# One timeline for embedding and attention in a vision-transformer layer with routed experts

**Profile.** How to read it: one execution, slowest core, us unless ns; L and a number is a source line. 1 busy time by engine, 2 the same in 40 slices (tenths; PEclk the granted TensorE clock), 3 DMA queues, 4 the chain that set the end, 5 groups by cost and what they waited for, 6 DMA issues and landing times. The chain is left out here.

```text
span 685.6 us, 13012 instructions
## 1 busy us (share of the span) xinstructions
PE 562.4 (82%) x3869; PEld 389.6 (57%) x3869; DVE 405.1 (59%) x1140; ACT 315.2 (46%) x564; POOL 177.9 (26%) x200
## 2 busy tenths in 40 slices
PE   1989998769878889797778877631999999999992
PEld 1989987423323443243333433320899898989982
DVE  5555455666758667666757661320477677677731
ACT  2143442335757546556557637310443544444350
POOL 0263533210110115011500222452020331233033
PEclk9999999856989968999899989955999999999997
DMA  8766557430131112311231000043343654472222
GB/s 264 192 212 210 205 184 241 149 122 1 49 94 49 33 48 90 89 40 44 77 93 47 31 10 24 31 133 113 107 140 85 160 153 141 90 175 34 54 32 31
DMA packets 49138, 69.83 MB, mean 102 GB/s; under 512 B 7608, under 2 KB 32915, under 8 KB 49104
## 3 DMA queue, kind: packets, MB, share of 16 engines
q1 hardware_dynamic: 38064, 53.13, 25.5%
q0 software_dynamic: 6288, 7.77, 6.4%
q10 hardware_dynamic: 4752, 8.52, 3.4%
HBM read 46.10 MB, written 23.72 MB: 102 GB/s over the span
## 5 line engine op out<-in xcount | busy, mean ns | idle before, releaser
L289 DVE CUSTOM_DVE_ANT_0 masked<-bank,rel 128x512 bf16<-128x512 f32 x256 | 167.0, 688 | 77.5 <-PE bank L280 70.1
L958 ACT ACTIVATE probs<-bank 128x512 f32<-128x512 f32 x256 | 138.7, 594 | 106.5 <-PE bank L866 105.3
L280 PE MATMUL bank<-stacks 54*128 54x512 f32 x256 | 72.0, 559 | 42.2 <-DVE top_score L289 33.6
L1437 POOL DMA_INDIRECT out_dram<-given,taken x32 | 50.5, 1579 | 161.9 <-DVE given L1383 154.6
L280 PEld LDWEIGHTS bank<-stacks 54*128 54x128 f32 x256 | 26.5, 203 | 110.9 <-DVE top_score L289 79.3
L1330 ACT ACTIVATE act_raw<-bank,b1T 128x512 f32<-128x512 f32 x64 | 43.7, 688 | 78.4 <-PE bank L181 56.6
L1370 DVE TENSOR_TENSOR hidden<-act_raw,hidden 128x512 fp32r<-128x512 f32 x64 | 44.1, 691 | 59.0 <-ACT hidden L1338 59.0
L879 PE MATMUL bank<-probs,v_aug 128*32 128x512 f32 x512 | 75.8, 669 | 0.1
L866 PE MATMUL bank<-stacks 56*128 56x512 f32 x256 | 69.0, 530 | 0.0
L1142 POOL TENSOR_TENSOR m_rows<-m_raw,m_rows 4x512 fp32r<-4x512 f32 x16 | 20.2, 1265 | 141.6 <-ACT m_raw L949 141.6
L862 PE MATMUL bank<-rel_fold,ident_fold 64*128 64x128 bf16 x512 | 42.8, 241 | 4.1 <-ACT probs L958 3.1
(11 more groups left out here) (166 smaller groups left out, 1206.6 us busy)
## 6 DMA issues: line engine op xcount, KB each, us to landing
stacks<-parts SPq DMA_DIRECT2D x192, 64.0 KB, 2.1
x_tiles_in<-in_x_dram SPq DMA_DIRECT2D x16, 512.0 KB, 5.4
parts<-qk_part ACTq DMA_DIRECT2D x32, 256.0 KB, 2.3
w_raw_even<-in_L_ffn_W_dram SPq DMA_DIRECT2D x6, 1024.0 KB, 7.4
x_tiles_in<-in_L_ffn_W_dram SPq DMA_DIRECT2D x5, 1024.0 KB, 4.9
h_and_ln<-in_L_ffn_W_dram SPq DMA_DIRECT2D x5, 1024.0 KB, 7.4
slots<-empty SPq DMA_DIRECT2D x8, 520.0 KB, 6.5
taken<-slots SPq DMA_DIRECT2D x8, 520.0 KB, 3.7
```

What stands on the lines that cost most here:

```text
L280: pe.matmul(psS[(k + side) % 3][:, :], q_stack[deep, g, pair, t * P:(t + 1) * P], k_stack[deep, g, pair, :], start=True, stop=True).then_i ...
L289: dve.tensor_tensor_reduce(masked[k % 3][:, :], psS[k % 3][:, :], rel[:, first:first + T], 1.0, LOWEST, ALU.add, ALU.max, top_score[g % 2] ...
L958: act.activation(probs[n // GH % 2][:, hd, n % 2, :], psP[(2 * k + i) % 3][:, :], ACT.Exp, scale=slope[g * GH + hd]).then_inc(p_done.sem, 1)
L1437: pool.indirect_dma_start(out=out[:, :], out_offset=bass.IndirectOffsetOnAxis(ap=taken[i][:, s, TOKEN:TOKEN + 1].bitcast(U32), axis=0), in ...
```

**Old kernel.**

| | before |
|---|---|
| measured time, median of three | 684.63 us |
| the profiled execution: its own time, its span | 687.42 us, 685.6 us |
| mean granted clock of TensorE, share of full speed | 0.909 |
| PE busy in the span | 562.4 us (82%) |
| DVE, ACT, POOL busy in the span | 405.1, 315.2, 177.9 us |
| the experts' first load of rows starts at | 472.73 us |

**Computes.**

```python
h = einsum('bhid,oi,od->bho', x, weighted_sum, weight)          # x: 4 x 512 x 256 x 4
q, k, v = split(layernorm(h) @ W_qkv + b_qkv, 3)                # 16 heads of 16
scores = einsum('bhtd,bhsd->bhts', q, k) / 4 + slope[h] * min(s - t, 0)
h = h + (softmax(scores) @ v) @ W_proj + b_proj
xf = layernorm(h)                                               # 2048 rows of 256
topv, topi = top_k(xf @ Wr + br, 2); gates = softmax(topv)
# each expert takes its first 512 tokens in order: 256 -> 1024 (gelu) -> 256, times the gate
out = h + scatter_add(gate * expert(xf[taken]))
```

**Modification.** The loops and the three lists of steps are replaced by one list that is written out for all batches and shared by all engines. It counts time in slots, one for each two heads by 128 keys of scores (32 in a batch). A batch's embedding lies in the slots -45 to -12 before its own attention, so that the embedding of batch b+1 falls among the slots of batch b's attention; only batch 0 has its embedding alone. In each slot every engine's work stands in the order: ACT's copies for the embedding, a pair of maxima and a pair of scores, second operations of DVE and POOL, further products on PE. The maxima run 13 slots (26 tiles) ahead, as before. The banks are divided anew: two for maxima, two for scores, one for the heads' sums, and three for all else. The embedding's copy to `h_in` moves from DVE to ACT, its normalisation from DVE to POOL, the attention's normalisation from ACT to POOL, the stores of queries and keys from ACT's queue to SP's; one buffer of transposed `x` takes the place of two. The experts' stage is not touched.

```diff
-LEAD = 26
-MIDDLE = 16
+QK = (0, 2, 1, 3)
...
+def timeline():
+    act_first, core, second, products = {}, {}, {}, {}
...
+    for n in range(2 * NT):
+        put(products, 2 * n - 45, "turn_x", n)
+        put(act_first, 2 * n - 44, "x_high", n)
+        put(second, 2 * n - 44, "x_low", n)
+        put(products, 2 * n - 42, "embed", n)
+    for t in range(NT):
+        put(act_first, 4 * t - 39, "h_copy", t)
+        put(second, 4 * t - 39, "stats", t)
+        put(second, 4 * t - 38, "normal", t)
+    for n in range(2):
+        put(products, 2 * n - 26, "turn_ln", n)
+        put(second if n == 0 else act_first, 2 * n - 25, "ln_high", n)
+        put(second, n - 24, "ln_low", n)
+        put(products, 2 * n - 14, "value", n)
+        put(second, 2 * n - 13, "value_out", n)
+    for j in range(4):
+        put(products, 2 * j - 22, "qk", j)
+        put(act_first, 2 * j - 21, "qk_out", j)
+        put(second, 2 * j - 21, "qk_low", j)
+        put(second, 2 * j - 20, "store", j)
+    for g, (load, copy) in enumerate(((-17, -10), (-9, -9), (-6, -3), (1, 5))):
+        put(second, load, "load", g)
+        put(second, copy, "copy_v", g)
+        put(products, 8 * g - 5, "rows", g)
+        put(act_first, 8 * g - 4, "rows_out", g)
+        put(second, 8 * g - 4, "rows_low", g)
+        put(second, 8 * g + 12, "heads_out", g)
+        put(products, 8 * g + 13, "heads", g)
+        put(second, 8 * g + 14, "y", g)
+    for p in range(NA // 2):
+        put(core, p - 13, "max", p)
+    for u in range(NU):
+        put(core, u, "scores", u)
+    for n in range(4 * NG):
+        put(products, 2 * n + 5, "values", n)
+    for at, what, n in ((38, "turn_y", 0), (38, "turn_y", 1), (40, "project", 0), (41, "project", 1),
+                        (45, "turn_rows", 0), (46, "turn_rows", 1), (47, "route", 0), (49, "rank", 0)):
+        put(products, at, what, n)
...
+def all_steps():
+    steps = []
+    slots = timeline()
+    for at in range(-45, NU * (NB - 1) + 51):
+        for slot in slots:
+            found = [(what, n, b) for b in range(NB) for what, n in slot.get(at - NU * b, ())]
+            steps += sorted(found, key=lambda item: ORDER[item[0]])
+    return steps
...
-        psS = bank[0:3]
...
-        psO, psP, psM = bank[3], bank[4:7], bank[7]
+        psS, psP, psO, psM, psX, psY = bank[0:2], bank[2:4], bank[4], bank[5], bank[6], bank[7]
...
+                    elif what == "max":
...
+                        pe.wait_ge(s_done.sem, s_done.at(b, 2 * n - 1))
+                        for side in range(2):
+                            deep = slice(side * SIDE, side * SIDE + MROW)
+                            pe.matmul(psS[side][:, :], q_stack[deep, g, pair, t * P:(t + 1) * P],
+                                      k_stack[deep, g, pair, :], start=True, stop=True).then_inc(s_full.sem, 1)
+                    elif what == "scores":
...
+                                if turn == 0:
+                                    pe.wait_ge(p_done.sem, p_done.at(b, 2 * n + side - 2))
+                                pe.matmul(psP[side][:, s * P:(s + 1) * P], ident_fold[half, turn, :],
+                                          rel_fold[half, turn, :], start=(turn == 0), stop=(turn == 1))
```

More of the change, by code:

```diff
@@ L83, in at @@
         return batch * self.credit + (self.credit + self.by * (event + 1))
[L86 to L94, removed]
-    steps = []
[L96 to L101, removed]
-    return steps
@@ L105, in attention_steps @@
[L105 to L152, removed]
@@ L155, in attention_begin, with put @@
[L155 to L174, removed]
+def timeline():
+    act_first, core, second, products = {}, {}, {}, {}
+    def put(slot, at, what, n=0):
+        slot.setdefault(at, []).append((what, n))
+    for n in range(2 * NT):
[36 more added lines that the diff above has]
+        put(products, at, what, n)
+    for at, what, n in ((39, "y_out", 0), (39, "y_out", 1), (46, "rows_copy", 0), (47, "rows_copy", 1),
+                        (50, "gap", 0)):
+        put(act_first, at, what, n)
+    for at, what, n in ((41, "sum", 0), (42, "sum", 1), (42, "moments", 0), (43, "moments", 1), (43, "norm", 0),
+                        (44, "norm", 1), (48, "logits", 0), (49, "choose", 0), (50, "gates", 0), (50, "place", 0)):
+        put(second, at, what, n)
+    return act_first, core, second, products
@@ new lines @@
+ORDER = {what: i for i, what in enumerate((
+    "max", "scores", "rows", "heads", "turn_y", "values", "turn_x", "embed", "turn_ln", "qk", "value", "turn_rows",
+    "project", "route", "rank", "x_high", "x_low", "h_copy", "rows_out", "rows_low", "y_out", "rows_copy", "gap",
+    "qk_out", "heads_out", "ln_high", "ln_low", "y", "value_out", "stats", "normal", "sum", "moments", "norm",
+    "logits", "choose", "gates", "place", "qk_low", "copy_v", "store", "load"))}
+def all_steps():
+    steps = []
+    slots = timeline()
[3 more added lines that the diff above has]
+            steps += sorted(found, key=lambda item: ORDER[item[0]])
+    return steps
@@ L227, in tower, with load_weights @@
         w2_first = [quarter[:, 2 + i, :].rearrange("p (k n) -> p k n", n=C) for i in range(2)]
+        w_loaded = [signal(f"w_loaded{i}", 1, 32) for i in range(2)]
+        w_split = signal("w_split", 2)
+        def load_weights(sp, pair, i, w1_raw, w2_raw):
+            sp.dma_start(w1_raw, w1.rearrange("e (c p) n -> e p c n", p=P)[pair * 2 + i]
+                         ).then_inc(w_loaded[i].sem, 16)
+            sp.dma_start(w2_raw, w2.rearrange("e (k p) n -> e p k n", p=P)[pair * 2 + i]
+                         ).then_inc(w_loaded[i].sem, 16)
         tokens = whole.enter_context(ExitStack())
@@ L269, in max_products @@
[L269 to L297, removed]
@@ new lines, in tower @@
+        v_next = tk("v_next", [P, NT, C], F32)
+        wtok = [tk(f"wtok{i}", [P, XD, CH, C], F32R) for i in range(2)]
+        wqkv = [tk(f"wqkv{i}", [P, CH, 3 * C], F32R) for i in range(2)]
+        bv_all = tk("bv_all", [P, C], F32)
+        bp_all = tk("bp_all", [P, C], F32)
+        bqk = tk("bqk", [P, 4], F32)
+        qscale = tk("qscale", [P, 2], F32)
+        bq_scaled = tk("bq_scaled", [P, 2], F32)
+        x_tile = [x_tiles_in[:, i, :] for i in range(2)]
+        xT = [tk(f"xT{i}", [P, XD * CH, P], F32R) for i in range(2)]
@@ new lines, in tower @@
+        h_in, ln = h_and_ln[:, 0, :, :], h_and_ln[:, 1, :, :]
+        stats_in = tk("stats_in", [P, NT, 6], F32)
+        moments_in = tk("moments_in", [P, NT, 2], F32)
+        var_in = tk("var_in", [P, NT], F32)
+        rstd_in = tk("rstd_in", [P, NT], F32)
+        lnT = [tk(f"lnT{i}", [P, CH, T], F32R) for i in range(2)]
+        qk_raw = tk("qk_raw", [P, 2, T], F32)
+        qk_part = [tk(f"qk_part{i}", [P, 2, T], F32R) for i in range(2)]
+        probs_all = tk("probs", [P, 2, GH, 2, T], F32)
@@ L702, in tower @@
+        probs = [probs_all[:, i, :, :, :] for i in range(2)]
         v_aug = tk("v_aug", [P, NT, H, 2 * D], F32)
@@ L704, in tower @@
         m_rows = tk("m_rows", [GH, 2, T], F32R)
-        probs = [tk(f"probs{i}", [P, GH, 2, T], F32) for i in range(2)]
         heads_t = tk("heads_t", [P, T], F32)
@@ L713, in tower @@
         rstd = tk("rstd2", [P, NT], F32)
-        shift = tk("shift", [P, NT], F32)
-        minus_shift = tk("minus_shift", [P, NT], F32)
         h = tk("h2", [P, NT, C], F32)
         rows = tk("rows", [P, NT, ROW], F32)
-        rowsT = tk("rowsT", [P, CH, T], F32)
+        empty = rows
+        rowsT = yT
         logits = tk("logits", [P, NT, E], F32)
@@ new lines, in tower @@
+        wtok32 = [qk_raw[:, i, :].rearrange("p (c n) -> p c n", c=CH) for i in range(2)]
+        wtok32 += [h_in[:, i * CH:(i + 1) * CH, :] for i in range(2)]
+        first_loaded, later_loaded, bp_loaded = sem("first_loaded"), sem("later_loaded"), sem("bp_loaded")
+        empty_ready, slots_cleared, rows_placed = sem("empty_ready"), sem("slots_cleared"), sem("rows_placed")
+        turned, w_product, w_high_part = sem("turned"), sem("w_product"), sem("w_high_part")
+        bias_ready, wtok_ready, wqkv_ready = sem("bias_ready"), sem("wtok_ready"), sem("wqkv_ready")
@@ new lines, in tower @@
+        folded, b1_ready, v_cleared, first_high = sem("folded"), sem("b1_ready"), sem("v_cleared"), sem("first_high")
+        x_loaded = [signal(f"x_loaded{i}", NT // 2, 16) for i in range(2)]
+        xt_full, xt_high, xt_done = signal("xt_full", 2 * NT), signal("xt_high", 2 * NT), signal("xt_done", 2 * NT)
+        em_full = signal("em_full", 2 * NT)
+        h_copied, stats_in_done = signal("h_copied", NT), signal("stats_in_done", NT)
+        moments_in_ready = signal("moments_in_ready", NT)
@@ new lines, in tower @@
+        var_in_ready, rstd_in_ready = signal("var_in_ready", NT), signal("rstd_in_ready", NT)
+        ln_ready, residual_ready = signal("ln_ready", NT), signal("residual_ready", NT)
+        lt_full, lt_high, lt_done = signal("lt_full", 2), signal("lt_high", 2), signal("lt_done", 2)
```

(202 more changed lines are left out.)

1075 lines of the change are left out of this document (398 added, 677 removed).

**Forecast.** Embedding was taken as bound by PE, attention by no engine alone; filling its gaps would end attention near 416 instead of 432 us, about 16 us gained, a steadier clock perhaps adding a few: 666 us, 640 to 692 eight times in ten.

**Effect.** Change in run time: +5.3%.

The changed kernel takes 722.77 us (median of four runs, 720.14 to 729.61) against 687.69 us for the kernel before, run beside it (median of four): a ratio of 1.0529, with a 95% interval of 1.0421 to 1.0637. It is slower, by about 35 us. The profiled execution took 720.96 us with a span of 719.1 us, and the mean granted clock was 0.896 instead of 0.909. The experts start at 506.60 us instead of 472.73 and take as long as before, so all of the loss lies ahead of them.

The account below looks back on a forecast made before the run.

Parts of the forecast that it names:

- slot 0: First exponential of the attention, put near 82 us: 17 loading, 35 batch 0's embedding alone, 30 the maxima ahead.
- the slots with embedding: The 84 slots where attention and embedding share the engines: 2.75 us each, 231 us in all.
- the end of the routing: Serial chain between attention and experts, PE busy 6.7 of 28 us: to stay as it was.
- the experts: The stage behind the routing, 212.6 us: to stay as it was.
- the last 44 slots: Attention slots without embedding: 2.35 us each, 103 us, a little longer than before because of two banks instead of three.
- The other side: Two banks force lockstep in attention slots: 3.2 us with embedding, 2.5 without, 710 us; slower by over 1%: chance 0.18.

**Why the prediction was wrong.**

The prediction was 666 us, a gain; measured were 722.77 us, a loss of 5.3%. The main cause of the loss is the order and the place of work on POOL, which the prediction did not price at all. The change makes POOL issue the eight scatters of the batch before, 10.1 us together, directly ahead of the low part of the row maxima that the next group's scores need, and gives it the normalisation of the attention's rows. PE, which takes its list in order, waited 15.3 us for the first and 18.4 for the second, against 1.0 and 3.9 before, and behind the longest wait of the first kind the granted clock was 0.57 in the mean over 20 us. With the normalisation on ACT again and the scatters two slots later, and all else as changed, the kernel took 694.28 us, 1.0098 of the kernel before: 28.5 of the 35 us. The scatters alone gave 22, the normalisation alone 10.

That accounts for most of the loss and not for the gain that failed to come: with POOL's list mended the kernel was still 28 us above the forecast. The profiled run of that kernel, the fastest of ten, has a span of 687.3 us, 18.3 above the 669 that the forecast's parts add up to; 12.5 of these lie ahead of slot 0, 7.0 in the slots with embedding, 2.5 in the end of the routing and 0.7 in the experts, while the last 44 slots are 4.4 below their term.

Step by step:

- The last 44 slots, without embedding, were put at 2.35 us each, 103 us. This step failed. They took 123.6 us, 2.8 each. The prediction looked there for the banks only. In fact PE stood for 12.6 us there behind POOL's scatters, and the granted clock of the stretch was 0.79. With the normalisation on ACT and the scatters later it took 98.6 us at a clock of 0.95. The price of two banks instead of three was there too: in that run PE waited 18.9 us for the readers of maxima and scores in these slots, against 11.1 before the change.
- A slot with embedding was put at 2.75 us: 2.90 were measured, 243.5 instead of 231 us. The reading was right that PE's work would simply add up there: PE was busy for 2.61 us a slot, near the 2.67 that the forecast added up from attention and embedding, and without a gap in stretches. The term that was too small is the waits, 0.08 us a slot in the forecast and 0.29 measured. PE idled 28.4 us in these 84 slots before and 24.0 after, as new waits took the place of old ones; the largest of the new ones are 6.9 us for rows normalised on POOL.
- Slot 0 was put at 82 us: it came at 93.9. The embedding of batch 0 now runs with nothing beside it. Up to slot 0 PE is busy for 58.4 us, at a mean clock of 0.85; between 10 and 65 us its longest waits are 6.5 us for a tile of x, 5.4 for the stacks from DRAM and 4.3 for a low part. Only the work of loading, embedding and maxima was priced, not these waits; with POOL's list mended the stretch still took 94.5 us.
- The end of the routing was to stay as it is, some 40 us: it took 45.6. In it PE waited 9.0 us for rows normalised on POOL; with the normalisation on ACT and the scatters later it took 42.9, with a wait of 6.3.

These four differences, 20.6, 12.5, 11.9 and 5.2 us, are 50 us, which is what lies between the sum of the forecast's parts (669) and the measured span (719.1).

- The other side was seen as a lockstep of all engines through two banks, at 3.2 and 2.5 us a slot and 710 us in all. That time is nearer to the measured one than the forecast, but not for its reason: in the changed kernel PE's waits for the readers of these banks are 23.0 us over the kernel, against 36.7 before. What two banks can cost was still rated low. The kernel before with two banks each, and nothing else changed, took 725.92 us, 4.8% more; its waits for the maxima's readers alone grew by 34.5 us. So, it is argued, part of what the new timeline gains by covering such waits only wins back what the banks given to the embedding cost. In 12 slots at full clock where embedding and attention run together, with two thirds of the embedding's products left out, only 2.6 of 5.6 us came back before those readers set the pace.

Open is what makes up the last 1%, with POOL's list mended. A third bank for the maxima of the last batch on top of that brought no gain (696.26 us): the wait went from the maxima to the exponentials, in part, and the clock of its trace was lower. Three banks for the scores were not tried, nor another start for batch 0.

The Trainium skill, "GPSIMD Engine Reference", section "4.1 Engine selection", advises VectorE for elementwise work, and calls POOL's one-input operations "roughly line-rate". The trace agrees with the advice and not with the rate: the normalisation of 128x256 values took 1224 ns on POOL here, and the same operation 505 ns in the mean on DVE in the embedding of the kernel before.

**What to carry to other kernels.**

When engines share one list of steps, cost each slot for every engine, the idle ones too: a 10 us burst on an engine that is 30% busy, put two slots ahead of something small and urgent, stopped the busiest one. Before counting on idle time, see how much of it there is where the work is to go; here 28 us over 84 slots, of which 4 were won, while the first batch and the last ran alone. And price what has to be given up for the overlap, here a third bank, by doing that part alone.

**What the runs showed of the hardware that was not expected.**

A stall of PE cost more than its length. After a wait of 7.7 us the same products took 0.78 instead of 0.47 us and 1.93 instead of 1.06, and the mean granted clock from 440 to 460 us was 0.57, a mix of its two levels, 2.4 and 1.2 GHz, though PE was busy for 14.2 of those 20 us. The Trainium skill, "TensorE: Matmul & The Clock Gate", section "Part 1: The HAM clock gate", says that the chip sets this clock by how busy PE has recently been; the trace agrees, in that the fall follows the wait.

How much such a stall adds up to is not shown. The last 44 slots kept PE busy for 89.5 us at a clock of 0.79 with two such stalls, of 4.9 and 7.7 us, and in the traces of three kernels whose scatters stand later, without these stalls, for 78.0, 83.2 and 85.2 us, at 0.95, 0.87 and 0.87.

The eight scatters held POOL for 10.1 us, 0.97 to 1.10 us each with 0.30 us between them, and nothing that stood behind them on its list was done in that time.
